# Attention with top-1 experts on one core: value matmuls moved to the end of a key-tile step, and expert slots staged further apart

## The diff under test

In attention, `attend` of the step before moves from between `shifted(2)` and the odd score unit to the very end of a step, behind `shifted(3)`. ScalarE copies the finished group sum (`take_zT`) in step 1 behind its second exponential instead of at the end of step 0. The gate matmuls (`gates`) move from step 2 to step 3, and VectorE's small operations move to later units. In the expert stage TensorE transposes the rows of pair q + 2 behind `mix(q)`; before, it transposed pair q + 1 ahead of it. ScalarE now cuts pair q + 1, normalizes pair q + 2 and takes the root for pair q + 3 in one turn of its loop, and VectorE finishes pair q - 1 in the turn in which it cuts pair q + 1. For this there are 12 row buffers instead of 8 and 4 sets of scales instead of 2, and `basis` moves to another place in memory. The amount of computation stays the same.

```diff
-    XR, RR, RP = 4, 6, 8
+    XR, RR, RP = 4, 6, 12
 ...
+        basis = [work[:, 3072 + 2 * i * D:3072 + 2 * (i + 1) * D].rearrange("p (j d) -> p j d", j=2) for i in range(2)]
-        basis = [k_free[:, at + 2 * i * D:at + 2 * (i + 1) * D].rearrange("p (j d) -> p j d", j=2) for i in range(2)]
-        rs4 = work[:, 7204:7216].rearrange("p (i w j) -> p i w j", i=2, w=3)
+        rs4 = work[:, 7204:7228].rearrange("p (i w j) -> p i w j", i=4, w=3)
 ...   ScalarE, attention
                         exponent(G, kt, h)
                         if kt == 0 and h == 2 and G + 1 < GALL:
                             high_shift(G + 1, (G + 1) % 2)
-                    if kt == 0 and G >= 1:
-                        take_zT(G - 1)
+                        if kt == 1 and h == 1 and G >= 1:
+                            take_zT(G - 1)
 ...   ScalarE, experts
-            take_std(0)
-            take_std(1)
+            for q in range(3):
+                take_std(q)
             normalize(0)
+            normalize(1)
+            high_xfT(0)
             for q in range(PQ):
-                high_xfT(q)
+                if q + 1 < PQ:
+                    high_xfT(q + 1)
+                if q + 2 < PQ:
+                    normalize(q + 2)
+                if q + 3 < PQ:
+                    take_std(q + 3)
                 keep_sum(q)
-                if q + 2 < PQ:
-                    take_std(q + 2)
-                if q + 1 < PQ:
-                    normalize(q + 1)
 ...   VectorE, attention
-                    if unit in (3, 4) and G >= 1:
-                        token_major(G - 1, unit - 3)
-                    if unit == 4 and G >= 3:
-                        take_scores(G - 3)
-                    if unit == 5 and G >= 1:
-                        token_major(G - 1, 2)
+                    if unit in (4, 5) and G >= 1:
+                        token_major(G - 1, unit - 4)
+                    if unit == 6 and G >= 3:
+                        take_scores(G - 3)
+                    if unit == 6 and G >= 1:
+                        token_major(G - 1, 2)
 ...   VectorE, experts
             for q in range(2):
                 row_bn(q)
                 row_aggr(q)
-            for q in range(2):
                 row_scales(q)
+            row_bn(2)
+            row_aggr(2)
+            row_scales(2)
+            low_xfT(0)
             for q in range(PQ):
-                low_xfT(q)
-                if q + 2 < PQ:
-                    row_bn(q + 2)
-                    row_aggr(q + 2)
-                row_targets(q)
-                finish(q)
-                if q + 2 < PQ:
-                    row_scales(q + 2)
+                if q + 1 < PQ:
+                    low_xfT(q + 1)
+                if q + 3 < PQ:
+                    row_bn(q + 3)
+                    row_aggr(q + 3)
+                if q >= 1:
+                    row_targets(q - 1)
+                    finish(q - 1)
+                if q + 3 < PQ:
+                    row_scales(q + 3)
+            row_targets(PQ - 1)
+            finish(PQ - 1)
 ...   TensorE, attention
                     shifted(G, kt, 0)
                     if G + 2 < GALL:
                         score_unit(G + 2, (G + 2) % NG, 2 * kt)
-                    if G >= 3 and kt == 2:
-                        gates(G - 3)
                     if G >= 7 and G % 4 == 3 and kt == 3:
                         ranks_of((G - 7) // 4)
+                    if G >= 3 and kt == 3:
+                        gates(G - 3)
                     shifted(G, kt, 1)
                     shifted(G, kt, 2)
-                    if TT * G + kt >= 1:
-                        attend(TT * G + kt - 1)
                     if G + 2 < GALL:
                         score_unit(G + 2, (G + 2) % NG, 2 * kt + 1)
                     shifted(G, kt, 3)
                     if G >= 3 and kt == 0:
                         transpose_x1(G - 3)
+                    if TT * G + kt >= 1:
+                        attend(TT * G + kt - 1)
 ...   TensorE, experts
             transpose_rows(0)
+            transpose_rows(1)
             for q in range(PQ):
-                if q + 1 < PQ:
-                    transpose_rows(q + 1)
                 mix(q)
+                if q + 2 < PQ:
+                    transpose_rows(q + 2)
```

More of the change, by code:

```diff
@@ L74, in xattn_ffn_kernel @@
                 mx_order.append(("mx", G + 2, 2 * kt))
-            if G >= 3 and kt == 2:
-                mx_order.append(("gt", G - 3))
             if G >= 7 and G % 4 == 3 and kt == 3:
                 mx_order.append(("ps", (G - 7) // 4))
+            if G >= 3 and kt == 3:
+                mx_order.append(("gt", G - 3))
             if G + 2 < GALL:
@@ L215, in xattn_ffn_kernel @@
         row_in = [k_free[:, i * RW:(i + 1) * RW] for i in range(RP)]
+        basis = [work[:, 3072 + 2 * i * D:3072 + 2 * (i + 1) * D].rearrange("p (j d) -> p j d", j=2) for i in range(2)]
         at = RP * RW
-        basis = [k_free[:, at + 2 * i * D:at + 2 * (i + 1) * D].rearrange("p (j d) -> p j d", j=2) for i in range(2)]
-        at += 4 * D
         xf = [work[:, 6144 + 2 * i * D:6144 + 2 * (i + 1) * D].rearrange("p (j d) -> p j d", j=2) for i in range(2)]
@@ L800, in normalize @@
             def normalize(q):
-                i = q % 2
                 act.wait_ge(row_scale, 2 * (q + 1))
@@ L805, in normalize @@
                 for j in range(2):
-                    nc.scalar.activation(xf[i][:, j, :], row_in[(2 * q + j) % RP][:, 0:D], ACT.Identity,
-                                         scale=rs4[:, i, 0, j:j + 1], bias=rs4[:, i, 1, j:j + 1]).then_inc(xf_done, 1)
+                    nc.scalar.activation(xf[q % 2][:, j, :], row_in[(2 * q + j) % RP][:, 0:D], ACT.Identity,
+                                         scale=rs4[:, q % 4, 0, j:j + 1], bias=rs4[:, q % 4, 1, j:j + 1]).then_inc(xf_done, 1)
             def keep_sum(q):
-                i = q % 2
                 if q >= 2:
@@ L813, in keep_sum @@
                 for j in range(2):
-                    nc.scalar.activation(basis[i][:, j, :], row_in[(2 * q + j) % RP][:, 0:D], ACT.Identity,
-                                         scale=rs4[:, i, 2, j:j + 1], bias=rs4[:, i, 1, j:j + 1]).then_inc(basis_done, 1)
+                    nc.scalar.activation(basis[q % 2][:, j, :], row_in[(2 * q + j) % RP][:, 0:D], ACT.Identity,
+                                         scale=rs4[:, q % 4, 2, j:j + 1], bias=rs4[:, q % 4, 1, j:j + 1]).then_inc(basis_done, 1)
             def high_xfT(q):
@@ L1042, in _ @@
                     if unit == 0 and batch_next:
-                        find_first(b)
+                        find_equal(b)
                     if unit == 0 and G >= 8 and G % 4 == 0:
@@ L1048, in _ @@
                     if unit == 1 and batch_next:
-                        pick(b)
+                        rank_ties(b)
                     if unit == 2 and G >= 2:
                         y_aggr(G - 2)
-                    if unit in (3, 4) and G >= 1:
-                        token_major(G - 1, unit - 3)
-                    if unit == 4 and G >= 3:
-                        take_scores(G - 3)
-                    if unit == 5 and G >= 1:
-                        token_major(G - 1, 2)
[L1058 to L1061, removed]
+                    if unit == 2 and batch_next:
+                        find_first(b)
+                    if unit == 3 and batch_next:
+                        pick(b)
+                    if unit in (4, 5) and G >= 1:
+                        token_major(G - 1, unit - 4)
                     if unit == 6 and batch_next:
                         place(b)
+                    if unit == 6 and G >= 3:
+                        take_scores(G - 3)
+                    if unit == 6 and G >= 1:
+                        token_major(G - 1, 2)
                     if unit == 7 and batch_ends:
-                        rank_ties(b)
+                        find_best(b)
                     if unit == 7 and batch_next:
@@ L1162, in row_scales @@
             def row_scales(q):
-                i = q % 2
+                i = q % 4
                 dve.wait_ge(row_std, q + 1)
-                if q >= 2:
-                    dve.wait_ge(basis_done, 2 * (q - 1))
-                nc.vector.reciprocal(rs4[:, i, 0, :], std4[:, i, :]).then_inc(row_rstd, 1)
+                if q >= 4:
+                    dve.wait_ge(basis_done, 2 * (q - 3))
+                nc.vector.reciprocal(rs4[:, i, 0, :], std4[:, q % 2, :]).then_inc(row_rstd, 1)
                 dve.wait_ge(row_rstd, q + 1)
-                nc.vector.scalar_tensor_tensor(rs4[:, i, 1, :], mv4[:, i, :, 0], -1.0, rs4[:, i, 0, :], ALU.mult, ALU.mult).then_inc(row_scale, 1)
+                nc.vector.scalar_tensor_tensor(rs4[:, i, 1, :], mv4[:, q % 2, :, 0], -1.0, rs4[:, i, 0, :], ALU.mult, ALU.mult).then_inc(row_scale, 1)
                 nc.vector.tensor_scalar(rs4[:, i, 2, :], rs4[:, i, 0, :], 1.0, None, ALU.add).then_inc(row_scale, 1)
```

## What the kernel has to compute

```python
# cross attention block: decoded = layernorm(x), encoded = ctx
q = decoded @ Wq.T + bq;  k = encoded @ Wk.T + bk;  v = encoded @ Wv.T + bv
qk = einsum('bhqd,bhkd->bhqk', q, k)          # no scaling
z = softmax(qk, axis=-1) @ v                  # per head, then heads joined
x1 = x + layernorm(z + decoded) * gamma + beta
# expert block: f = layernorm(x1)
scores = einsum('bsh,eh->bse', f, gate_w)
chosen = argmax(scores, axis=-1)
out = x1 + f + einsum('bsh,efh->bsef', f, expert_w)[chosen]
```

## Baseline

| | before |
|---|---|
| median of 3 executions | 749.67 us (743.21 to 752.16) |
| profiled execution, its own time | 748.38 us |
| span of its profile | 746.6 us |
| mean granted TensorE clock | 0.831 of full speed |
| busy: TensorE matmul (PE) | 562.8 us (75%) |
| busy: VectorE (DVE) | 494.3 us (66%) |
| busy: ScalarE (ACT) | 413.3 us (55%) |
| busy: GpSimd (POOL) | 296.4 us (40%) |

### Profiler output for the unedited kernel

How to read it: one execution, slowest core, us unless ns; L and a number is a source line. 1 busy time by engine, 2 the same in 40 slices (tenths; PEclk the granted TensorE clock), 3 DMA queues, 4 the chain that set the end, 5 groups by cost and what they waited for, 6 DMA issues and landing times.

```text
span 746.6 us, 10547 instructions
## 1 busy us (share of the span) xinstructions
PE 562.8 (75%) x3052; PEld 298.7 (40%) x3052; DVE 494.3 (66%) x995; ACT 413.3 (55%) x805; POOL 296.4 (40%) x513
## 2 busy tenths in 40 slices
PE   5999879988988888888888888888931544454453
PEld 4888633333333333333333333333221433344342
DVE  6888787988888888888888888886152233223321
ACT  5566526766667667667677667677513333333340
POOL 7222130443346345445456666646350222222222
PEclk8999957999999999999999999999555555555555
DMA  7899751324323224225324223221013111211100
GB/s 240 295 331 323 262 146 54 103 56 119 92 62 101 76 61 118 60 60 195 96 65 119 61 76 103 60 74 35 1 42 85 58 51 51 76 56 54 51 32 15
DMA packets 62598, 74.92 MB, mean 100 GB/s; under 512 B 21966, under 2 KB 37710, under 8 KB 62288
## 3 DMA queue, kind: packets, MB, share of 16 engines
q1 hardware_dynamic: 59088, 65.86, 30.2%
q0 software_dynamic: 3456, 8.41, 3.1%
HBM read 46.95 MB, written 28.33 MB: 101 GB/s over the span
## 4 chain that ended last, share of the span: by engine, by line
PE 64%; ACT 13%; issue 10%; DVE 8%; DMA 2%; SPq 1%; POOL 1%; ACTq 0%; POOLq 0%; DVEq 0%
PE ps L1350 18%; PE ps L1210 14%; PE ps L1335 14%; PE ps L1230 8%; ACT work L774 6%; DVE row_max L872 3%; PE ps L1416 3%; ACT work L806 3%; PE ps L1366 2%; ACT zT L764 2%; DVE work L1139 2%; PE ps L1256 2%; PE ps L1273 1%; ACT work L780 1%; DMA sh_scr<-shift_parts 1%
## 5 line engine op out<-in xcount | busy, mean ns | idle before, releaser
L872 DVE TENSOR_REDUCE row_max<-ps 128x2 f32<-128x1024 f32 x256 | 307.1, 1211 | 72.1 <-PE ps L1230 71.6
L774 ACT ACTIVATE work<-ps 128x512 f32<-128x512 f32 x512 | 272.3, 604 | 135.4 <-PE ps L1335 135.3
L1335 PE MATMUL ps<-q_op,k_op 50*128 50x512 f32 x512 | 173.2, 465 | 20.1 <-ACT work L774 10.7
L1350 PE MATMUL ps<-work,v_aug 128*32 128x512 f32 x1024 | 149.3, 658 | 0.8 <-ACT work L774 0.7
L1230 PE MATMUL ps<-k_op,q_op 48*128 48x512 f32 x512 | 133.8, 487 | 5.3 <-DVE row_max L872 5.3
L1335 PEld LDWEIGHTS ps<-q_op,k_op 50*128 50x128 f32 x512 | 75.7, 198 | 79.8 <-ACT work L774 44.0
L1230 PEld LDWEIGHTS ps<-k_op,q_op 48*128 48x128 f32 x512 | 54.9, 198 | 124.8 <-DVE row_max L872 56.2
L674 POOL DMA_INDIRECT out<-q_free,work x40 | 39.4, 985 | 138.8 <-DVE q_free L1187 132.7
L1416 PE MATMUL ps<-identity,work 128*128 128x128 f32 x80 | 22.3, 434 | 90.2 <-ACT work L806 90.2
L1187 DVE TENSOR_TENSOR q_free<-ps,k_free 128x512 f32<-128x512 f32 x20 | 13.8, 692 | 112.4 <-PE ps L1210 112.4
L798 ACT ACTIVATE work<-work,eps 128x2 f32<-128x2 f32 x20 | 5.9, 295 | 91.2 <-DVE work L1148 91.2
(11 more groups left out here) (157 smaller groups left out, 869.4 us busy)
## 6 DMA issues: line engine op xcount, KB each, us to landing
op_scr<-parts SPq DMA_DIRECT2D x32, 512.0 KB, 4.0
q_op<-op_scr SPq DMA_DIRECT2D x64, 128.0 KB, 2.7
k_op<-op_scr SPq DMA_DIRECT2D x64, 128.0 KB, 2.9
k_free<-sorted_scr SPq DMA_DIRECT2D x40, 128.5 KB, 2.1
work<-in_ctxT SPq DMA_DIRECT2D x8, 512.0 KB, 5.7
work<-in_x SPq DMA_DIRECT2D x8, 512.0 KB, 6.0
q_op<-op_scr SPq DMA_DIRECT2D x64, 64.0 KB, 2.5
k_op<-op_scr SPq DMA_DIRECT2D x64, 64.0 KB, 2.8
```

The source lines that it names most:

```text
L774: nc.scalar.activation(probs[:, s % STEPS, h, :], st_bank("st", G, kt, h), ACT.Exp).then_inc(exp_done, 1)
L872: nc.vector.reduce_max(row_max[:, i, unit:unit + PAIRS * TT + 1:PAIRS * TT], mx_bank("mx", G, unit), AX_X).then_inc(max_done, 1)
L1335: nc.tensor.matmul(bank, k_op[rows_of, pair, kt * P:(kt + 1) * P], q_op[rows_of, pair, :], start=True, stop=True).then_inc(st_ready, 1)
L1350: ins = nc.tensor.matmul(ps[2 * DH * h:2 * DH * (h + 1), ZT_BANK, :], v_aug[:, G % 2, kt, h, :], probs[:, s % STEPS, h, :], start=(kt == 0 ...
```

## A guess before measuring

Both stages were taken as rings of engines waiting for one another, with VectorE to become attention's limit and TensorE's 4.0 us plus waiting the experts'. 749.7 - 36 (attention) - 74 (experts) = 640 us, range 618 to 668.

## Measured

New time over old: 0.917, so faster.

| | before | after |
|---|---|---|
| median of 3 executions | 749.67 us (743.21 to 752.16) | 688.62 us (684.04 to 705.88) |
| ratio | | 0.917, 95% interval 0.902 to 0.932 |
| profiled execution, its own time | 748.38 us | 688.62 us |
| span of its profile | 746.6 us | 686.8 us |
| attention, first shifted matmul to last value matmul | 437.5 us | 467.4 us |

A forecast was written before the change was run, and what follows sets the result against it.

The forecast's parts named there:

- 36 us to come from attention: Attention: value block covers the last exponential's wait and VectorE becomes the limit; 30 groups x 1.2 us = 36 us saved.
- 74 us from the experts: Expert stage: 4.1 us less per pair, 19 times, 78 us, less a few for longer filling: 74 us saved.
- the opened ring among the experts: Expert stage: with pairs two to three apart, engines stop waiting in turn; a pair falls from 8.37 to 4.3 us.
- about TensorE's 4.0 us plus some waiting, 4.3 us a pair: Expert stage: new pair time, from TensorE's busy 4.0 us plus waiting between ScalarE and VectorE, 4.3 us.
- 1.2 us back in each group, 30 times: Attention: of VectorE's 2.2 us wait in a group, 1.2 us is regained, over 30 groups 36 us.
- "rest" for the new handover: Attention: what remains of VectorE's 2.2 us wait per group after 1.2 us back, going to the group sum's new handover.
- The forecast's strongest way to the other side: Attention: denser work halves TensorE's clock from 0.97, groups last at least 23.2 us, total about 970 us; chance of slower 0.01.

## Afterwards

### Why the prediction was right about the direction and wrong about the size

The forecast was 640 us from 749.7, with 36 us to come from attention and 74 us from the experts; 688.6 us was measured. The expert stage gave 90 us, attention cost 30 us, and 749.7 - 90 + 30 is the measured time within 2 us.

**The main cause of the gain: the opened ring among the experts.** Before, transposes, mix, finish, scales and normalize of neighbouring pairs followed one another, a pair took 8.37 us, and TensorE waited 3.98 us of them for normalized rows. After, a pair takes 3.47 us and TensorE waits 0.17 us there. Nineteen intervals of 4.90 us are 93 us; the stretch behind attention fell from 203.5 to 113.2 us. With attention exactly as before and only the expert stage changed, attention took 437.9 us (437.5 before), the stretch behind it 113.1 us, and the profiled execution 658.9 us. This part was right in its mechanism and too small in size. The step that was off is the term "about TensorE's 4.0 us plus some waiting, 4.3 us a pair". Those 4.0 us were measured at a granted clock of 0.57 (610 to 650 us of the kernel before), and I took them as a floor. With TensorE busy 27.8 of 40 us instead of 19.9 the clock was 0.99, its work in a pair about 2.4 us, the four transposes took 0.66 us instead of 1.12, and the limit passed to the ring of ScalarE and VectorE at 3.47 us.

**The main cause of the shortfall: attention did not gain 36 us, it lost 30.** The step that failed is "1.2 us back in each group, 30 times": a group at the full clock stayed at 13.27 us (13.13 before), which is 40 of the 66 us between the forecast and the measurement. Most of the rest, about 25 us, is time at the lower clock, for which the sum had no term. Three things came together.

1. *The gain of the value block was over-sized.* I expected 1.2 us a group because the block would cover the last exponential of the step before. At the full clock the plain step did fall, from 2.84 to 2.61 us. But with three score banks the fourth shifted matmul now waits 0.41 us for the first exponential of its own step, and the block stands behind this wait. With the gates and the copy of the group sum in their old places, and VectorE's new places kept, a full-clock group took 12.40 us against 13.13 before: 0.7 us, or about 22 us in 30 groups, and not 36. No run tells the block's share in this from that of VectorE's places.
2. *Two of the other moves gave it back.* I had allowed a "rest" for the new handover and had not priced the gates at all. The gates in the fourth key tile cost 0.64 us a group: put back alone, they brought the group from 13.27 to 12.63 us. They take a slot of the two alternating score buffers; in the fourth tile they waited 0.44 us for a maximum that VectorE reached late, behind the first of two token transposes, and the odd score unit then waited another 0.52 us for the maximum behind the second. The step with the gates lasted 4.37 us (362.92 to 367.29) against 3.72 us for the step with the gates in the kernel with gates and copy put back (384.64 to 388.36). The late copy of the group sum cost 0.23 us more (12.63 to 12.40 us when put back too). Together 0.87 us, which is more than the 0.73 us of the first point. So the group at the full clock stayed at 13.27 us. These prices hold for the value block at the end of a step; with the block back in the middle, a group took 13.77 us with the gates in either tile.
3. *The clock was granted less often.* Attention had the lower of TensorE's two levels (1.2 instead of 2.4 GHz) for 61 us before and for 140 us after (mean granted clock 0.93 and 0.85). What this costs is read best from the kernel with only the gates put back: two groups with the same instructions took 18.67 us at the lower level and 12.63 at the upper one, so a microsecond at the lower level loses 1 - 12.63 / 18.67 = 0.32 us. The 79 us more are about 25 of the 30 us lost. The price bears a test: the kernel with only the expert stage changed ran four times at mean clocks from 0.932 to 0.845, and its attention, estimated as span less the 219 us of the other stages, is 428 to 469 us; with 0.32 us taken off for each microsecond at the lower level, all four are at 420 us within 1 us. The same sum, an estimate, gives 419 us for the kernel before and 423 us for the kernel after, 445 us with the value block alone put back, 407 us with the gates alone put back, and 401 us with gates and copy put back.

The forecast's strongest way to the other side was this clock, as an all-or-nothing event at about 970 us. It happened in part, and the sum had nothing for that: a group in which the clock fell took 14.0 to 20.1 us instead of 13.3.

**What moved the clock is not settled.** In the kernel after, the falls begin in the fourth key tile, around the gates; the one shown by 369.20 to 384.75 us began at about 379 us, behind the 0.52 us wait. In the kernel before they came mostly once in four groups, in the group that also closes a batch, about 1 us behind the start of the gates in the third tile, and were soon over (seven of them cost 24 us at the lower level; the other 35 us lie at the two ends of attention). The falls follow the gates: of the 76 falls inside attention in the eight profiled executions, some 65 begin within 3 us behind the start of the gates' short matmuls (8 columns), in whichever tile these stand, out of the 13 us or so of a group. No kernel without gates was run, so this is where the clock falls and not yet why. The Trainium skill, "TensorE: Matmul & The Clock Gate", section "A second HAM failure mode: psum-queue depth-cycling", says that a TensorE which idles briefly and often between groups of matmuls while it cycles through PSUM banks can swing between the two levels. The traces agree in so far as the level falls right behind waits of only about half a microsecond. They do not show that these waits are the cause: the group from 355.93 us has the same two waits, 0.44 and 0.52 us, and kept the full clock; 432 us instead of 417 us of matmuls in attention, with extra ones in just that gap, left the clock at 0.85; and a kernel with the value block in its old place, gates in the old tile and only the copy late had 0.88. Busier is not enough either: two groups stayed at the lower level throughout with TensorE busy 18.7 of 20.1 us and 18.4 of 18.7 us.

Chance has a part too. The span and mean clock of each execution give an estimate of its time at the lower level in attention, if the rest is as in the profiled execution of that kernel. It is 35 to 125 us in 14 executions of the kernel before; 26, 56, 115 and 151 us with only the expert stage changed, so with the same attention; and 127, 140 and 179 us in the kernel after. With parts put back it is 70 to 173 us (value block), 91 to 157 (gates), and 56 to 115 (gates and copy); with the extra matmuls it is 75 to 139. Only the kernel with the old places of block and gates and the late copy is clear of the kernel before timed beside it: 120 to 277 us against 35 to 90. That speaks for the late copy, with VectorE's new places, bringing the clock down there. For the kernel after itself, how much of the lower clock belongs to the new order, and which of its waits brings it, stays open: the medians, 688.6 and 668.7 us with attention put back, point the same way as the traces, and their ranges overlap.

### What to carry to other kernels

Price the busy time of an engine at the clock it will have, not the one it had: when a ring opens, TensorE's "floor" at half clock can halve, and the limit passes to the next ring. When a block is moved to cover a wait, ask which buffer the instruction ahead of it will need next: the wait may only change its name. A change made of several moves should be measured move by move in groups at one clock; here the value block, with VectorE's places, gave 0.7 us a group, two other moves took 0.9 back, and the total hid all three.

### What was not expected of the hardware

- The same kernel took 649.5 us at a mean granted clock of 0.932 and 689.8 us at 0.845.
- A group of attention stayed at the lower clock for its whole 20.12 us with TensorE busy 93% of it, and one of another kernel for its 18.67 us with TensorE busy 99% of it, while the expert stage, with TensorE busy 27.8 of 40 us, was granted 0.99.
- Half the clock made a group with the same instructions 1.48 times as long (18.67 against 12.63 us), although VectorE and ScalarE were busy as long as before (11.3 and 9.4 us against 11.3 and 9.5): TensorE, busy 11.7 of 12.6 us at the full clock, leaves no gap at the lower one (18.4 of 18.7 us).
